# Sparse top-k attention pipeline: a different order of the work inside one step

## What was changed

In each step TensorE issues the transpose of the thresholds behind the scores of stage f and no longer behind those of c3. The count of the previous c2 signs moves from ahead of c0 to behind the scores of c2, the scores of c2 move ahead of the count of c0, and the value products ahead of the count of c1. ScalarE copies the thresholds ahead of the exponentials, the copies of counts come last in a step, and the second part of q and k (step 5) is copied behind the two signs. VectorE takes the reciprocal and the pieces 1 and 2 of a step (bias adds, moments, output) ahead of the remainder p_lo.

```diff
--- before.py
+++ after.py
@@ -90,14 +90,14 @@
 
 def jobs(i, g):
 
-    out = ["c3"] if on("c3", i) else []
+    out = [name for name in ("c3", "c0") if on(name, i)]
+    if (g in (1, 2, 3, 5, 6) and on("front", i)) or (g in (4, 7) and on("back", i)):
+        out.append("x")
+    if on("f", i):
+        out.append("f")
     if g in TURN and sets_on(i, g):
         out.append("t")
-    if on("c0", i):
-        out.append("c0")
-    if (g in (1, 2, 3, 5, 6) and on("front", i)) or (g in (4, 7) and on("back", i)):
-        out.append("x")
-    out += [name for name in ("f", "c1", "c2") if on(name, i)]
+    out += [name for name in ("c1", "c2") if on(name, i)]
     if on("f", i if g else prev(i)):
         out.append("v")
     return out
@@ -730,21 +730,21 @@
 
                 for g in range(STEPS):
                     scores("c3", g)
-                    turn(g)
-                    if g % 4:
-                        count_sign(2, g - 1)
                     scores("c0", g)
                     extra(g)
                     scores("f", g)
+                    turn(g)
                     if g in (0, 4) and half_on(i):
                         wait(pe, s_cnt, i, g // 4)
                     select(g, 0)
                     scores("c1", g)
+                    scores("c2", g)
                     count_sign(0, g)
-                    scores("c2", g)
+                    if g % 4:
+                        count_sign(2, g - 1)
                     select(g, 1)
+                    values(g)
                     count_sign(1, g)
-                    values(g)
                     if g % 4 == 3:
                         count_sign(2, g)
 
@@ -849,11 +849,6 @@
                 px = slot[SLOT["x"]]
                 for g in range(STEPS):
                     copy_values(g)
-                    if "t" in jobs(i, g):
-                        f = TURN.index(g)
-                        wait_full(act, i, g, "t")
-                        n = SETS * PARTS * HH
-                        act.copy(thrT[f][:, :], slot[SLOT["t"]][:, :].bitcast(BF16)[0:n, 0:S]).then_inc(s_thrT.sem, 1)
                     if on("f", i if g else prev(i)):
                         gp = (g - 1) % STEPS
                         wait(act, s_probs, i, g)
@@ -872,6 +867,11 @@
                         wait_full(act, i, g, "x")
                         act.mul(parts[:, 0, 0:S], px[:, 0:S], Q_SCALE).then_inc(s_part0.sem, 1)
                         act.copy(parts[:, 0, S:2 * S], px[:, S:2 * S]).then_inc(s_part0.sem, 1)
+                    if "t" in jobs(i, g):
+                        f = TURN.index(g)
+                        wait_full(act, i, g, "t")
+                        n = SETS * PARTS * HH
+                        act.copy(thrT[f][:, :], slot[SLOT["t"]][:, :].bitcast(BF16)[0:n, 0:S]).then_inc(s_thrT.sem, 1)
                     if on("f", i):
                         wait(act, s_plo, i, g - 1 + on("f", prev(i)))
                         wait_full(act, i, g, "f")
@@ -881,12 +881,11 @@
                         wait(act, s_qkvg, i, 2)
                         wait(act, s_vparts, i, 0)
                         act.activation(sq[:, :, :], qkvg[:, :, 0:2 * D], ACT.Square).then_inc(s_sq.sem, 1)
+                    sign(1, g)
+                    sign(2, g)
                     if g == 5 and fr:
                         wait(act, s_rest, i, 2)
                         act.copy(parts[:, 1, :], rest[:, :]).then_inc(s_part1.sem, 1)
-                    sign(1, g)
-                    sign(2, g)
-                    copy_counts(g)
                     if g == 2 and fr:
                         act.copy(v_parts[:, bass.ds(r_next, 1), :, :, 0:DH].rearrange("p r t h d -> p (r t) h d"),
                                  qkvg[:, :, 2 * D:3 * D].rearrange("p t (h d) -> p t h d", h=H)).then_inc(s_vp1.sem, 1)
@@ -895,6 +894,7 @@
                     if g == 3 and fr:
                         wait(act, s_tz, i, 1)
                         act.activation(temp_w[:, 1:2], temp_w[:, 0:1], ACT.Tanh, scale=0.5).then_inc(s_texp.sem, 1)
+                    copy_counts(g)
 
             run(act, body)
             section_end(act, "act")
@@ -1099,6 +1099,12 @@
                         dve.tensor_scalar(mask_d[g % 2][:, :, :, :].rearrange("p a t s -> p (a t s)"), slot[SLOT["c3"]][:, :], 0.0, None,
                                           ALU.is_ge).then_inc(s_dmask.sem, 1)
                     piece(g, 0)
+                    if g in (1, 5) and on("f", prev(i) if g == 1 else i):
+                        f = 1 if g == 1 else 0
+                        wait(dve, s_av, i, 2 if g == 1 else 2 * on("f", prev(i)) + 4)
+                        dve.reciprocal(rden[f][:, :, :], av[f][:, :, :, VW - 1]).then_inc(s_rden.sem, 1)
+                    piece(g, 1)
+                    piece(g, 2)
                     if on("f", i if g else prev(i)):
                         gp = (g - 1) % STEPS
                         wait(dve, s_phi, i, g + on("f", prev(i)))
@@ -1110,8 +1116,6 @@
                         dve.tensor_tensor(p_lo[gp % 2][:, :, :, :].rearrange("p a t s -> p (a t s)"),
                                           weights[gp % 2][:, :, :, :].rearrange("p a t s -> p (a t s)"),
                                           p_hi[gp % 2][:, :, :, :].rearrange("p a t s -> p (a t s)"), ALU.subtract).then_inc(s_plo.sem, 1)
-                    piece(g, 1)
-                    piece(g, 2)
                     if on("c3", i):
                         if g in (0, 4):
 
@@ -1122,10 +1126,6 @@
                         dve.scalar_tensor_tensor(out=weights[g % 2][:, :, :, :].rearrange("p a t s -> p (a t s)"), in0=slot[SLOT["f"]][:, :], scalar=0.0,
                                                  in1=weights[g % 2][:, :, :, :].rearrange("p a t s -> p (a t s)"),
                                                  op0=ALU.is_ge, op1=ALU.mult).then_inc(s_probs.sem, 1)
-                    if g in (1, 5) and on("f", prev(i) if g == 1 else i):
-                        f = 1 if g == 1 else 0
-                        wait(dve, s_av, i, 2 if g == 1 else 2 * on("f", prev(i)) + 4)
-                        dve.reciprocal(rden[f][:, :, :], av[f][:, :, :, VW - 1]).then_inc(s_rden.sem, 1)
                     piece(g, 3)
                     piece(g, 4)
                     piece(g, 5)
```

## The computation

```python
# x: (32, 256, 128), 16 heads of 8; xn = layernorm(x)
q, k, v = heads(xn @ Wq + bq), heads(xn @ Wk + bk), heads(xn @ Wv + bv)
qn = q / max(norm(q), 1e-12);  kn = k / max(norm(k), 1e-12)
temp = sigmoid(xn.mean(axis=1) @ Wt + bt) + 0.5
scores = einsum('bhqd,bhkd->bhqk', qn, kn) / temp[:, None, None, :]
vals, idx = top_k(scores, 64)            # 64 of 256 in each row
attn = zeros.at[rows, idx].set(softmax(vals))
out = einsum('bhqk,bhkd->bhqd', attn, v) -> (B, S, D) @ Wo + bo
gate = sigmoid(xn @ Wg + bg)
result = x + gate * out + (1.0 - gate) * xn + xn @ sign(weight).T
```

## Baseline

| | |
|---|---|
| median of 3 runs | 2271.52 us (2268.08 to 2271.97) |
| the profiled execution | 2274.27 us, span 2272.4 us |
| PE busy | 1616.0 us (71%) |
| DVE busy | 1759.5 us (77%) |
| ACT busy | 1483.1 us (65%) |
| POOL busy | 1648.7 us (73%) |

### One profiled run, no edit

One profiled execution on the slowest core, in us unless ns is written; L12 is line 12 of the kernel. 1 busy time (PEld: TensorE's weight loads), 2 busy tenths in 40 slices (PEclk: granted clock), 3 DMA queues, 4 the chain that ended last, 5 costly groups with the idle time before them and its releaser, 6 DMA issues. The chain is left out here.

```text
span 2272.4 us, 72222 instructions
## 1 busy us (share of the span) xinstructions
PE 1616.0 (71%) x21623; PEld 1242.7 (55%) x21624; DVE 1759.5 (77%) x3973; ACT 1483.1 (65%) x2063; POOL 1648.7 (73%) x4693
## 2 busy tenths in 40 slices
PE   2467788888888888888888888888887886621110
PEld 1245666666666666666666666666666665410010
DVE  4324888888889899989889989899998888732522
ACT  1345787777778778888778777777788875420000
POOL 4566888888888888888888888888888888510000
PEclk9756999999999999999999999999999988555555
DMA  2442222222222222222222222222222000001000
GB/s 38 75 72 45 45 48 48 47 47 47 47 47 47 47 47 47 47 47 47 47 47 47 47 45 47 45 47 47 47 49 49 9 8 10 7 11 33 18 19 21
DMA packets 161729, 93.22 MB, mean 41 GB/s; under 512 B 11868, under 2 KB 161580, under 8 KB 161580
## 3 DMA queue, kind: packets, MB, share of 16 engines
q1 hardware_dynamic: 160220, 90.90, 22.5%
q10 hardware_dynamic: 1360, 0.66, 0.1%
HBM read 9.07 MB, written 40.76 MB: 22 GB/s over the span
## 5 line engine op out<-in xcount | busy, mean ns | idle before, releaser
L614 PE MATMUL slot<-q_stack,k_stack 128*128 (+1 forms) x5120 | 878.4, 295 | 242.3 <-DVE mask_d L1099 112.0
L810 ACT ACTIVATE mask_a<-slot 128x1024 bf16<-128x1024 f32 x768 | 762.9, 1024 | 131.4 <-PE slot L614 124.9
L614 PEld LDWEIGHTS slot<-q_stack,k_stack 128*128 (+1 forms) x5120 | 481.7, 101 | 439.5 <-issue 243.5
L1090 DVE MAX8 top<-p_sel 128x8 f32<-128x256 f32 x1024 | 388.5, 421 | 62.9 <-issue 61.8
L1099 DVE TENSOR_SCALAR mask_d<-slot 128x1024 bf16<-128x1024 f32 x256 | 312.9, 1222 | 95.3 <-PE slot L614 94.0
L645 PE MATMUL p_sel<-k_stack,q_stack 128*128 (+1 forms) x1024 | 275.6, 291 | 77.8 <-DVE top L1090 76.2
L625 PE MATMUL p_cnt<-half_bf,mask_a 128*128 128x1 bf16 x6144 | 270.3, 165 | 26.3 <-ACT mask_a L810 21.0
L648 PE MATMUL p_sel<-neg_ident,mask_d 128*128 128x128 bf16 x2048 | 275.6, 231 | 0.0
L625 PEld LDWEIGHTS p_cnt<-half_bf,mask_a 128*128 128x128 bf16 x6144 | 232.0, 98 | 68.7 <-ACT mask_a L810 44.7
L648 PEld LDWEIGHTS p_sel<-neg_ident,mask_d 128*128 128x128 bf16 x2048 | 211.9, 103 | 20.9
L878 ACT ACTIVATE expd<-slot,scale_now 128x1024 f32<-128x1024 f32 x128 | 142.8, 1115 | 74.2 <-PE slot L614 67.9
(11 more groups left out here) (224 smaller groups left out, 3392.4 us busy)
## 6 DMA issues: line engine op xcount, KB each, us to landing
q_stack<-parts SPq DMA_DIRECT2D x288, 64.0 KB
k_stack<-parts SPq DMA_DIRECT2D x288, 64.0 KB
parts_scratch<-parts SPq DMA_DIRECT2D x192, 64.0 KB
value_scratch<-v_parts SPq DMA_DIRECT2D x32, 200.0 KB
q_stack<-thrT SPq DMA_DIRECT2D x320, 12.0 KB
x_in<-in_L_attn_x SPq DMA_DIRECT2D x32, 128.0 KB, 2.2
base_scratch<-base_r SPq DMA_DIRECT2D x32, 128.0 KB
gate_scratch<-gate_r SPq DMA_DIRECT2D x32, 128.0 KB
```

Source lines behind the costliest of these rows:

```text
L614: mm = pe.matmul(slot[SLOT[st]][:, hh * 512 + kt * S:hh * 512 + (kt + 1) * S], operand(k_stack, st, h, kt * P, P), operand(q_stack, st, h, ...
L810: act.activation(mask_a[j][:, :, :, :].rearrange("p a t s -> p (a t s)"), slot[SLOT[C[j]]][:, :], ACT.Sign).then_inc(s_mask[j].sem, 1)
L1090: ins = dve.max(top8[gp // 4][:, qt, hp, :], p_sel[:, qt * S:(qt + 1) * S])
```

## Measured

Change in run time: +0.62%.

The changed kernel takes 2285.47 us (median of 4 runs, 2282.82 to 2286.55), against 2271.74 us (4 runs) for the kernel before: a ratio of 1.0062 with a 95% interval of 1.0044 to 1.0079, or 13.7 us more. The profiled execution took 2285.67 us (span 2283.8 us).

A forecast was written before the change was run, and what follows sets the result against it. VectorE, busiest at eight to nine tenths, was taken to bound the kernel, so its added or removed idle time counts. Sum: 2271.5 + 22 + 10 - 13 - 8 = 2282.5; predicted 2282 us, range 2250 to 2308.

The forecast's parts named there:

- a term of -8 us: TensorE: value products ahead of a count and slots freed sooner in step 5 trim waits by 0.25 us a batch.
- The idle time forecast in step 2: VectorE, remainder behind the bias add: 0.9 us of new idle time, about 0.7 us kept per batch, +22 us.
- The gain of step 3: Bias and temperature pieces ahead of the remainder, third stage's products get their slot sooner: 0.4 us back, -13 us.
- The later transpose: Step 7: thresholds' transpose and copy stand between scores and exponential, about 0.3 us more after ScalarE's idle time, +10 us.
- No stall on the transfers of the threshold rows: Threshold rows leave 3 us later but are issued some 6 us before the next half reads them: no stall expected.
- The strongest way to a faster kernel: Earlier third-round scores remove a third of VectorE's 30.3 us waiting in 400 us: about 2250 us; faster overall 0.31.

## Review

### Why the number was right and the account of it only in part

**The main cause of the 13.7 us is the place of one ScalarE copy, which the prediction did not price.** Of the parts that the change consists of it cost most, 12.9 us; the gap in step 2, told below, cost more, but it belongs to an order of VectorE that wins as much in step 3. In step 5 the copy of the second part of q and k had moved behind the two sign activations. VectorE needs it for the third part and stood some 0.4 us for it in every pass (8.2 us in 19 passes); the step took 7.91 us in place of 7.53 us. With that copy alone put back ahead of the signs the changed kernel took 2272.6 us, within the measurement's uncertainty of the 2271.5 us of the kernel before (ratio 1.0004, 0.9986 to 1.0023), and the step 7.41 us. The prediction had read step 5 as a small gain, as part of a term of -8 us for value products ahead of a count and slots freed sooner. The slots are freed sooner: TensorE's wait of 24.8 us in 17 passes until VectorE had read its slot in step 5 is gone. But that step of the prediction failed: it followed TensorE's slots and not what VectorE itself waits for later in the same step. The Trainium skill, on the page "PSUM — Partial Sum Buffer" in the section "Engine vs sequencer instructions", says that the queues of ScalarE and VectorE are strictly first in, first out. By that rule an early-ready copy waits for the 2.1 us of signs that the program puts ahead of it, and the trace agrees: the copy began at 1039.80, as the signs that began at 1037.79 ended, though its input had been ready since 1036.88 by VectorE's timeline. From the end of the exponential at 1037.19 to those signs ScalarE stood idle for 0.60 us, about the length of the copy, so ahead of them the copy fits into time that is idle anyway.

**The idle time forecast in step 2 was there, in its size.** With the remainder p_lo behind the bias add, 0.9 us of new idle time for VectorE were forecast, of which 0.7 us is kept; measured were 1.09 us in each pass (20.7 us in 19 passes), and the step grew from 7.26 to 8.00 us. With the remainder put back ahead of the bias add in step 2 alone the changed kernel took 2266.9 us, 18.5 us less, close to the 22 us forecast. How it is made up is less close: at full clock step 2 won 0.94 us and steps 3 and 5 lost more than half of it again, so that a pass was 0.38 us shorter, and the other 0.68 us of its 1.06 us came with less time at a low clock, which the forecast does not have. That the two times agree is in part luck. The page "Perfetto Trace Analysis" of the Trainium skill, in the section "Optimization Strategy", reads the same gap in every pass, on the engine that should be saturated, as a possible sign that memory for the next tile is short. Here an edit of the order alone, with the same buffers, took the gap away, so the measurement decides for the order.

**The gain of step 3 was forecast at half its size.** 0.4 us was forecast and 0.75 us measured (7.36 to 6.61 us). Behind the pieces the remainder no longer waits 0.46 us for p_hi. The slot of c1 is free earlier (TensorE's wait for it, 8.5 us in 19 passes, is gone), and the wait for the maxima shrinks, in one pass of each from 0.43 to 0.17 us. 0.43 us of the gain came back as a loss when step 2 was repaired, so part of it exists only because the step was entered late. The two steps cancel, and VectorE's new order alone did not slow the kernel before: 2268.7 us against 2273.3 us (ratio 0.9981, 0.9966 to 0.9995). The prediction had put step 2 and step 3 at a net loss of 9 us. The loss of step 2 therefore is no net cost of that order: it is what the order leaves to be won.

**The later transpose costs, as forecast.** +10 us was forecast from step 7 alone, because transpose and copy then stand between the scores and the exponential, and would make it 0.3 us later. Over 19 passes the exponential of step 7 began 2.13 us after the start of the step's mask in the kernel before and 2.58 us after it in the changed one, 0.45 us later. With the transpose and its copy put back the changed kernel took 2279.1 us, 6.3 us less, at the edge of the uncertainty; steps 3 and 7 were 0.21 and 0.27 us shorter at full clock, step 7 in the only two steps without a low clock. No stall on the transfers of the threshold rows was forecast, and no row of the waits from 500 to 1600 us names one.

**The new order on TensorE is probably a gain, as forecast.** With the old order of counts, c2 scores and value products the changed kernel took 2290.9 us, 5.4 us more, but the intervals of the two ratios to the kernel before overlap (1.0057 to 1.0103, and 1.0044 to 1.0079 for the changed kernel). The strongest way to a faster kernel was that a third of VectorE's waits for scores and maxima would go; from 500 to 1600 us they fell from 84.6 to 70.8 us, a sixth, and the waits of steps 2 and 5, 28.9 us, outweighed that. The prediction reads both waits as ones that end with TensorE; for the maxima the row names no engine, only "issue", so that is by the program and not by the trace.

The sum of the parts, VectorE's order -4.6, the copy +12.9, the transpose +6.3, TensorE's order -5.4, is +9.2 us where 13.7 were measured. The other 4.5 us may be uncertainty of the measurements, each part being good to a few us, or what the parts do to one another (VectorE's order was measured on the kernel before, the others on the changed one), the later copy of the counts, which was not tried alone, or the clock: the granted clock was 0.840 to 0.850 in the four runs of the changed kernel, and 0.854 on average in 28 later runs of the kernel before. Which of them, stays open. So 2282 us was close to 2285.5 us by luck in part: an unpriced loss in step 5 (12.9 us) stood in for a step 3 gain that was priced too low, which made VectorE's order +9 us in the forecast and -4.6 us in the measurement.

### What to carry to other kernels

When a block moves on one in-order engine, list for every operation that it now stands ahead of who waits for that operation, and for the block itself when its input is ready. A wait may be off the path in the step where it is made and come back as a wait of the busiest engine later in the same step. Judge a new order piece by piece and step by step: here the parts were worth about -5, +13, +6 and -5 us, the smaller ones at the edge of what could be measured, and with two of the moves left out (the copy, and the remainder in step 2) the rest of the change made the kernel 0.9% faster than before (2251.9 us).

### What the runs showed of the hardware that was not expected

The granted clock of TensorE falls from 2.4 to 1.2 GHz once or more in nearly every pass, and the changed order moves the places. Windows of the changed kernel: a stretch of step 5 and 6 with TensorE busy, its pause until VectorE's mask, and what followed; then step 0 of an earlier pass (busy us by engine, granted clock, DMA share, GB/s).

```profile
1040.00:1041.50 1.50, 1.50 (x23) 1.01 (x19) 1.09 (x5) 1.50 (x4) 1.50 (x6) 1.00 0.00 0
1041.50:1043.20 1.70, 0.07 (x2) 0.00 (x0) 1.70 (x4) 0.99 (x1) 1.54 (x7) 1.00 0.00 0
1043.20:1046.20 3.00, 2.95 (x23) 2.29 (x24) 2.86 (x10) 1.11 (x1) 2.75 (x8) 0.50 0.00 0
```

```profile
998.88:1006.38 7.50, 7.01 (x74) 5.41 (x75) 5.72 (x10) 5.77 (x8) 7.34 (x20) 0.55 0.37 68
```

The same step 0 in the kernel before:

```profile
1046.81:1053.77 6.96, 6.10 (x80) 4.83 (x81) 5.90 (x11) 5.60 (x8) 6.88 (x18) 0.75 0.45 63
```

After a pause of 1.7 us in step 6 the clock stood at half, 0.50, for the next 3 us. It cost next to nothing there: step 6 takes 7.99 us at full clock and mostly 8.05 us at 0.79, VectorE being busy for some 7.5 us of it. In step 0 of the pass shown VectorE is busy for 5.7 of 7.5 us, with waits of 1.1 and 0.4 us before the maxima; that step takes 7.5 us at a granted 0.55 and 6.3 us at full clock, and in the kernel before 7.0 us at 0.75. So what a low clock costs depends on the step in which it falls, from next to nothing to 1.2 us, and an order of work also moves the time through it: the low clock added 1.35 us to a pass of the changed kernel and 1.15 us to one before, a difference of 0.20 us in one execution of each.
